# A decoder layer on one core: a rebuilt opening, warming matmuls on a constant tile, and another split of the inner slots

## The edit

Twelve float32 matmuls on a tile of ones go ahead of the first projection on TensorE. The constants and the inputs x are loaded in more pieces, the cosines and sines ahead of the slot weights. The low part of the first value and gate weights moves from GpSimd to VectorE. The inner slots no longer pass through a raw copy: ScalarE writes the high part straight from PSUM, and VectorE makes the low part from PSUM in one instruction over 64 partitions, while the low part of the slot weights takes two of 32. The second and third chunk of the inner slots move from the opening into the steps of units 0 and 1, and the input's last half is split on ScalarE and GpSimd. The reciprocal of unit 0 moves behind its causal scores. The diff is cut to its core:

```diff
@@ sync engine: loads
                 sp.dma_start(raw_tiles[:, :, W_K], by_tile[:, :, W_K]).then_inc(ld_w, 16)
+                sp.dma_start(con[:, C_COS:C_TRI], consts[:, C_COS:C_TRI]).then_inc(ld_cos, 16)
                 sp.dma_start(ws1_raw, ws1).then_inc(ld_ws1, 16)
                 sp.dma_start(raw_tiles[:, :, W_VG], by_tile[:, :, W_VG]).then_inc(ld_wv0, 16)
                 sp.dma_start(wraw[:, W_S:W_END], w_pairs[0][:, W_S:W_END]).then_inc(ld_wv0, 16)
-                sp.dma_start(con[:, :], consts).then_inc(ld_con, 16)
-                sp.dma_start(xraw[:, :, T:B * T], x_feat[:, :, T:B * T]).then_inc(ld_xr, 16)
+                sp.dma_start(con[:, C_TRI:C_END], consts[:, C_TRI:C_END]).then_inc(ld_con, 16)
+                sp.dma_start(xraw[:, :, T:2 * T], x_feat[:, :, T:2 * T]).then_inc(ld_x1, 16)
+                sp.dma_start(xraw[:, :, 2 * T:B * T], x_feat[:, :, 2 * T:B * T]).then_inc(ld_xr, 16)
...
                 sp.wait_ge(x_ok, 2)
-                sp.wait_ge(s1_ok, 4)
-                sp.wait_ge(s1_last, 2)
+                sp.wait_ge(xr_ok, 1)
                 sp.dma_start(ctxf[:, :, :, :], ctx_feat).then_inc(ld_tail, 16)
@@ tensor engine
                 def slot_inner(c):
 
+                    if c == 2:
+                        pe.wait_ge(s1_ok, 2)
                     bank, t = S1_CHUNKS[c]
...
+                pe.wait_ge(warm, 1)
+                for n in range(WARM):
+                    pe.matmul(ps[:, 5, 0:P], val[:, 0, 0, 0:P], val[:, 0, 1, 0:P], start=True, stop=True)
 
                 pe.wait_ge(x_ok, 1)
                 project_q(0)
                 project_k(0)
                 pe.wait_ge(ws1_ok, 1)
                 slot_inner(0)
-
-                pe.wait_ge(ld_con, 16)
                 for tt in range(TT):
                     project_vg(0, tt)
-                pe.wait_ge(s1_ok, 2)
+                pe.wait_ge(s1_ok, 1)
                 slots(0)
-                scores(0)
-
-                pe.wait_ge(x_ok, 2)
-                pe.wait_ge(s1_full, 1)
-                slot_inner(1)
-                slot_inner(2)
+                pe.wait_ge(ld_con, 16)
...
                 def step(u):
-                    if u > 0:
-                        scores(u)
+                    scores(u)
+                    if u == 0:
+                        pe.wait_ge(x_ok, 2)
+                    elif u == 1:
+                        pe.wait_ge(xr_ok, 1)
                     project_q(u + 1)
-                    if u == 0:
-                        pe.wait_ge(s1_full, 2)
+                    if u < 2:
+                        slot_inner(u + 1)
                     slot_scores(u)
                     project_k(u + 1)
                     turn_scores(u)
-                    if u == 0:
-                        pe.wait_ge(s1_ok, 4)
+                    if u < 2:
+                        pe.wait_ge(s1_ok, u + 2)
                     slots(u + 1)
@@ scalar engine
-                def inner_full(c):
+                def inner_high(c):
 
                     bank, t = S1_CHUNKS[c]
                     act.wait_ge(s1_mm, c + 1)
-                    act.activation(s1_raw[:, t], ps[:, bank, 0:t.stop - t.start], ACT.Identity,
-                                   bias=con[:, C_ONECOL:C_ONECOL + 1]).then_inc(s1_full, 1)
+                    act.activation(s1[:, t], ps[:, bank, 0:t.stop - t.start], ACT.Identity,
+                                   bias=con[:, C_ONECOL:C_ONECOL + 1]).then_inc(s1_hi, 1)
...
                 copy(ws1h, ws1_raw).then_inc(ws1_hi, 1)
+                swap_q(0)
                 act.wait_ge(ld_wv0, 32)
                 split_vg(0)
                 split_ws2(0)
-                swap_q(0)
+                act.wait_ge(ld_con, 16)
+                inner_high(0)
                 swap_k(0)
-                act.wait_ge(ld_con, 16)
-                inner_full(0)
-                act.wait_ge(s1_full, 1)
-                copy(s1[:, 0:T], s1_raw[:, 0:T]).then_inc(s1_cp, 1)
+                act.wait_ge(ld_x1, 16)
+                copy(xh[:, :, T:2 * T], xraw[:, :, T:2 * T]).then_inc(x_hi, 1)
+                for tt in range(TT):
+                    gate_tanh(0, tt)
+                    values(0, tt)
+                exp_slots(0)
                 act.wait_ge(ld_xr, 16)
-                copy(xh[:, :, T:B * T], xraw[:, :, T:B * T]).then_inc(x_hi, 1)
...
+                copy(xh[:, :, 2 * T:B * T], xraw[:, :, 2 * T:B * T]).then_inc(xr_hi, 1)
...
                     off_diagonal(u)
-                    if u == 0:
-                        inner_full(1)
-                        inner_full(2)
-                        act.wait_ge(s1_full, 3)
-                        copy(s1[:, T:B * T], s1_raw[:, T:B * T]).then_inc(s1_cp, 1)
-                    else:
+                    if u > 0:
                         gate_tanh(u, 1)
...
                     swap_q(u + 1)
+                    if u < 2:
+                        inner_high(u + 1)
@@ vector engine
                 def low_ws2(p):
 
                     ve.wait_ge(ws_hi, p + 1)
-                    ve.tensor_tensor(ws2[64:128, :], wraw[64:128, W_S:W_END], ws2[64:128, :].bitcast(F32), ALU.subtract).then_inc(w_s, 1)
...
                     for q in (32, 96):
-                        ve.tensor_tensor(s1[q:q + 32, t], s1_raw[q:q + 32, t], s1[q:q + 32, t].bitcast(F32), ALU.subtract).then_inc(done, 1)
+                        ins = ve.tensor_tensor(ws2[q:q + 32, :], wraw[q:q + 32, W_S:W_END], ws2[q:q + 32, :].bitcast(F32), ALU.subtract)
+                    ins.then_inc(w_s, 1)
+
+                def low_inner(c):
+
+                    bank, t = S1_CHUNKS[c]
+                    ve.wait_ge(s1_hi, c + 1)
+                    ve.scalar_tensor_tensor(out=s1[64:128, t], in0=ps[64:128, bank, 0:t.stop - t.start], scalar=con[64:128, C_ONECOL:C_ONECOL + 1],
+                                            in1=s1[64:128, t].bitcast(F32), op0=ALU.add, op1=ALU.subtract).then_inc(s1_ok, 1)
...
+                ve.memset(val[:, 0, :, 0:P], 1.0).then_inc(warm, 1)
                 ve.wait_ge(ld_xf, 16)
...
-                ve.wait_ge(ld_con, 16)
+                ve.wait_ge(ld_cos, 16)
                 times_cos(0, ps_q, qcos, pe_q, po_qr, ve_qcos)
                 times_cos(0, ps_k, kcos, pe_k, po_kr, ve_kcos)
+                ve.wait_ge(wv_hi, 1)
+                low_part(W_VG).then_inc(w_vg, 1)
+                low_inner(0)
                 low_ws2(0)
-                low_inner(slice(0, T), 1, s1_ok)
                 ve.wait_ge(x_hi, 1)
-                low_x(slice(T, B * T))
+                low_x(slice(T, 2 * T))
                 gates(0, 0)
                 clip(0)
                 gates(0, 1)
                 cumulate(0)
-                inverse_sums(0)
...
                     causal_scores(u)
                     if u == 0:
-                        low_inner(slice(2 * T, B * T), 2, s1_last)
+                        inverse_sums(0)
...
                     times_cos(u + 1, ps_q, qcos, pe_q, po_qr, ve_qcos)
+                    if u < 2:
+                        low_inner(u + 1)
                     scaled_scores(u)
@@ gpsimd
-                low_vg(0)
-                po.wait_ge(ld_con, 16)
+                po.wait_ge(ld_cos, 16)
                 q_times_sin(0)
                 rotate_q(0)
                 rotate_k(0)
+                po.wait_ge(xr_hi, 1)
+                po.tensor_tensor(xl[:, :, 2 * T:B * T], xraw[:, :, 2 * T:B * T], xh[:, :, 2 * T:B * T].bitcast(F32), ALU.subtract).then_inc(xr_ok, 1)
...
                     if u == 0:
-
-                        po.wait_ge(s1_cp, 2)
-                        for i, q in enumerate((32, 96)):
-                            t = slice(T, 2 * T)
-                            po.tensor_tensor(s1[q:q + 32, t], s1_raw[q:q + 32, t], s1[q:q + 32, t].bitcast(F32), ALU.subtract).then_inc(s1_ok, 1)
-                            po.wait_ge(s1_ok, 3 + i)
-                    else:
+                    if u > 0:
                         inverse_root(u - 1)
```

More of the change, by code:

```diff
@@ L167, in decoder_layer @@
         ld_wq0, ld_wv0 = sem("ld_wq0"), sem("ld_wv0")
-        ld_xr, ld_mask = sem("ld_xr"), sem("ld_mask")
+        ld_x1, ld_xr, ld_mask, ld_cos = (sem("ld_" + n) for n in ("x1", "xr", "mask", "cos"))
         wq_hi, wk_hi, wv_hi, ws_hi, wo_scaled, wo_hi = (
@@ L173, in decoder_layer @@
         gn_ok, x0_hi, x_hi, x_ok = sem("gn_ok"), sem("x0_hi"), sem("x_hi"), sem("x_ok")
-        ws1_hi, ws1_ok, s1_mm, s1_full, s1_ok = (sem(n) for n in ("ws1_hi", "ws1_ok", "s1_mm", "s1_full", "s1_ok"))
-        s1_cp, s1_last = sem("s1_cp"), sem("s1_last")
+        ws1_hi, ws1_ok, s1_mm, s1_hi, s1_ok = (sem(n) for n in ("ws1_hi", "ws1_ok", "s1_mm", "s1_hi", "s1_ok"))
+        warm, xr_hi, xr_ok = sem("warm"), sem("xr_hi"), sem("xr_ok")
         pe_q, pe_k, pe_s, pe_vg, pe_a, pe_p, pe_okt, pe_qet, pe_w2, pe_o, pe_ogt, pe_wo = (
@@ L208, in decoder_layer @@
         xraw = ctxf[:, 0:2, :, :].rearrange("p b k s -> p (b k s)").rearrange("p (k t) -> p k t", k=KT)
```

(42 more changed lines are left out.)

## The program it belongs to

```python
q = rope((hs @ Wq.T).reshape(B, T, H, DK)); k = rope((hs @ Wk.T).reshape(B, T, H, DK))   # 16 heads of 128
v = (hs @ Wv.T).reshape(B, T, H, DV);       g = (hs @ Wg.T).reshape(B, T, H, DV)
s = clip(hs @ Ws1.T @ Ws2.T + bs2, -CLAMP, CLAMP)             # slots: rank 16 inside, 64 slots per head
z = cumlogsumexp(s, over time); es = exp(s); enz = exp(-z)
A = where(causal, q k^T * scale, 0)
ok = enz * (A @ es);  qv = softmax(ok)
W2 = where(causal, (qv * enz) @ es^T, 0);  o = W2 @ v
out = (rmsnorm(o) * g_norm_weight * g * sigmoid(g)) @ Wo.T
x = layernorm(x + out)                                        # B = 4, T = 256, D = 256
```

## Baseline

| what | value |
|---|---|
| median of 3 runs | 531.03 us |
| the profiled execution's own time | 531.46 us |
| its span | 529.7 us |
| TensorE matmul busy | 507.3 us (96%) |
| VectorE busy | 426.3 us (80%) |
| ScalarE busy | 308.0 us (58%) |
| GpSimd busy | 268.4 us (51%) |
| TensorE's share of the chain that ended last | 90% |

### One profiled run, no edit

The page is one execution under the profiler, slowest core; times in us unless marked ns, Lnnn a source line. Parts: engine busy times, 40 slices in busy tenths (PEclk is TensorE's granted clock), DMA queues, the critical chain, the costliest instruction groups (busy, mean ns, idle before and its releaser), DMA issues.

```text
span 529.7 us, 10737 instructions
## 1 busy us (share of the span) xinstructions
PE 507.3 (96%) x3602; PEld 444.8 (84%) x3602; DVE 426.3 (80%) x876; ACT 308.0 (58%) x845; POOL 268.4 (51%) x216
## 2 busy tenths in 40 slices
PE   4699999999999999999999999999999989899996
PEld 4578888888888888888888888888888857889895
DVE  3868888898988888888888888888888977767675
ACT  4555756575657565656665666566656543536533
POOL 2445755575548454845484557455745535112011
PEclk9989999999999999999999999999999999899999
DMA  8183020002000200010011001000000020000001
GB/s 279 74 344 160 1 85 2 21 1 85 1 21 1 87 1 20 11 77 21 2 29 57 21 2 61 24 22 2 1 1 2 0 80 1 1 1 22 20 1 40
DMA packets 5733, 22.31 MB, mean 42 GB/s; under 512 B 560, under 2 KB 1840, under 8 KB 4144
## 3 DMA queue, kind: packets, MB, share of 16 engines
q1 hardware_dynamic: 5680, 21.64, 11.4%
HBM read 20.59 MB, written 1.05 MB: 41 GB/s over the span
## 4 chain that ended last, share of the span: by engine, by line
PE 90%; DVE 3%; issue 1%; ACT 0%; POOL 0%; POOLq 0%; DVEq 0%; ACTq 0%
PE ps L278 52%; PE ps L333 5%; PE ps L366 4%; PE ps L343 3%; PE ps L380 3%; PE ps L382 3%; PE ps L381 3%; PE ps L473 3%; PE ps L389 3%; PE ps L334 3%; PE ps L450 2%; PE ps L367 1%; PE ps L357 1%; PE ps L345 1%; PE ps L351 1%
## 5 line engine op out<-in xcount | busy, mean ns | idle before, releaser
L1230 POOL TENSOR_TENSOR rot<-rot,con 128x512 f32<-128x512 f32 x64 | 82.0, 1281 | 75.4 <-ACT rot L591 71.6
L591 ACT ACTIVATE rot<-ps 64x512 f32<-64x512 f32 x128 | 76.0, 594 | 47.6 <-DVE rot L850 46.1
L278 PE MATMUL ps<-xh,wh 128*128 128x256 f32 x256 | 79.7, 311 | 6.7 <-DVE wl L938 6.7
L278 PE MATMUL ps<-xl,wh 128*128 128x256 f32 x256 | 73.7, 288 | 0.0
L278 PE MATMUL ps<-xh,wl 128*128 128x256 f32 x256 | 73.7, 288 | 0.0
L1251 POOL TENSOR_TENSOR rstd<-ss,con 128x4 f32<-128x4 f32 x32 | 32.6, 1019 | 79.8 <-DVE ss L912 79.8
L642 ACT ACTIVATE sq<-ps 128x512 f32<-128x512 f32 x32 | 19.1, 598 | 77.8 <-PE ps L382 77.8
L278 PEld LDWEIGHTS ps<-xh,wh 128*128 128x128 f32 x256 | 50.1, 196 | 12.2 <-issue 12.1
L881 DVE RECIPROCAL enzT<-cum 128x256 f32<-128x256 f32 x32 | 56.1, 1753 | 1.1
L278 PE MATMUL ps<-wh,xh 128*128 128x512 f32 x128 | 55.4, 433 | 0.0
L617 ACT ACTIVATE ee<-ps,nmx 128x64 f32<-128x64 f32 x128 | 38.5, 312 | 22.9 <-DVE nmx L893 22.7
(11 more groups left out here) (142 smaller groups left out, 1467.9 us busy)
## 6 DMA issues: line engine op xcount, KB each, us to landing
wraw<-w_pairs SPq DMA_DIRECT2D x7, 1088.0 KB, 4.9
woraw<-wo_pairs SPq DMA_DIRECT2D x8, 256.0 KB, 2.7
ctxf<-ctx_feat SPq DMA_DIRECT2D x1, 2048.0 KB, 7.7
ctxt<-ctx_tok SPq DMA_DIRECT2D x1, 2048.0 KB, 12.2
acc<-x_tok SPq DMA_DIRECT2D x1, 1024.0 KB, 9.1
w1raw<-w SPq DMA_DIRECT2D x1, 1024.0 KB, 13.5
rot<-w SPq DMA_DIRECT2D x1, 1024.0 KB, 4.8
ctxf<-x_feat SPq DMA_DIRECT2D x1, 768.0 KB, 7.8
```

The lines of the kernel that those rows point to most:

```text
L278: mm = pe.matmul(o, a, b, start=first and n == 0, stop=last and n == len(ops) - 1)
L591: return act.activation(o, i, ACT.Copy)
L1230: po.tensor_tensor(heads(dst[:, :]), heads(src[:, :]), sin2, ALU.mult).then_inc(done, 1)
```

## On the chip

New time over old: 1.0037, so close to no change.

The changed kernel takes 532.63 us (median of 14 runs, 532.17 to 535.24), the kernel before 530.72 us (median of 14, 529.65 to 532.37). The ratio is 1.0037, with a 95% interval from 1.0024 to 1.0050: 1.9 us slower, where 3.4 us faster had been forecast. The execution that was profiled took 535.24 us, with a span of 533.5 us. It is the slowest of the 14, in good part by its end: from the scores of the last unit on it took 103.8 us, where the profile of before took 102.2.

A forecast was written before the change was run, and what follows sets the result against it. TensorE was taken to bound the kernel after its start, its chain of waits 90% matmuls. Unit 1 starting 4.8 us earlier, less 1.4 us of moved inner slots, gave about 3.4 us: 527.6 us, range 525.0 to 530.2.

The forecast's parts named there:

- The warming gives the half-rate loss back, but TensorE then stands from about 10.2 to 13 us: Opening: warming matmuls recover about 2.8 us lost by 30 slow first matmuls, but TensorE then waits for low value and gate weights.
- The scores of unit 0 come forward by about 1.5 us: Opening: values start where they did; unit 0's scores come 1.5 us or so earlier, as VectorE splits inner slots once from PSUM.
- The reciprocal behind the causal scores is worth 2 us: Unit 0: the 1.75 us reciprocal on VectorE no longer precedes the causal scores TensorE waits for, a gain of 2 us.
- The low inner slots, ahead of the scaled scores, make a new wait of some 2 us: Before unit 1: its low inner slots stand before the scaled scores behind q's swap, a new wait of some 2 us.
- Unit 1 starts near 32 us, 4.8 earlier: End of the opening: unit 1's scores, at 36.77 us before, start near 32; less the moved 1.4, about 3.4 us gained.
- the strongest other side: Both new pauses drop the clock and doubled low slot weights delay every pair: 533 us; slower by over 0.3% had chance 0.06.
- 1.4 us of inner slots move from the opening into unit 1: Unit 1: about 1.4 us of inner slots moved there from the opening, subtracted from the 4.8 us gain.
- The doubled low slot weights: Each pair of heads: VectorE's doubled low slot weights delay every pair; part of the 533 us case, no size of its own.

## Afterwards

### Why the prediction was wrong

The main cause: the change did save time in the opening, but it placed what it moved so that TensorE lost it again at once (the scores of unit 2 start at 49.84 us, before at 49.85), and it slowed every pair of heads by a part that has nothing to do with the opening. Three losses were shown by runs. Two new pauses of TensorE, each followed by a fall of its clock in the profiled execution, cost 1.7 us by the falls alone: with idle matmuls in both pauses, which only keep the clock up, the kernel took 530.95 us in place of 532.63. The third chunk of the inner slots, moved into unit 1, cost 2.1 us there: moved with its split into the second pause it brought unit 1 from 15.22 to 13.04 us, and the time from 530.95 to 529.57. And the low slot weights in two VectorE instructions cost 1.5 us: put alone into the kernel before, they raised the time from 530.73 to 532.21, 1.0 us of it in the units that end a pair.

With the opening even, 1.3 of the 1.9 us between the two kernels lie at the pair ends; the other 0.6 us was not located. That the falls are not a matter of the profiled executions alone is seen in the clock of all runs: the mean granted clock was 0.992 in the changed kernel (14 runs), 0.9945 in the kernel before (34 runs) and 0.996 with both pauses filled (12 runs).

Point by point:

- **The warming gives the half-rate loss back, but TensorE then stands from about 10.2 to 13 us.** Right. The 30 first matmuls sped up from the 1.2 GHz level to the 2.4 GHz level at 7.3 us, and TensorE waited from 10.6 to 13.05 for the low value weights, where the values had begun at 13.04 before. So as this kernel stands the warming bought nothing: it made the wait longer, and the clock fell behind it; without the warming the kernel took 532.68 us, with it 532.63. The Trainium skill, page "TensorE: Matmul & The Clock Gate", section "What's actually happening", says that "the default state is throttled, and activity releases the throttle"; the trace agrees, with 0.211 us for 256 columns in the first matmuls of the kernel before and 0.12 once matmuls had run. The column of the granted clock does not show this: it stands at 1.00 in the stretch from 7.5 to 10 us of the kernel before, where the matmuls were slow.
- **The scores of unit 0 come forward by about 1.5 us.** Mis-sized: 0.45 us. Behind the pause for the low value weights the granted clock fell to 0.50 and the values took 4.55 us; with the pause filled the scores came forward by 1.56 us (16.73 against 18.29). The sum held the pause and not the fall behind it.
- **The reciprocal behind the causal scores is worth 2 us.** Right: the wait of 2.29 us for these scores is gone, and the slot scores of unit 0 began at 21.44 in place of 25.89, the rest of that gain coming from the chunk that moved away (1.4 us) and the earlier scores.
- **The low inner slots, ahead of the scaled scores, make a new wait of some 2 us.** Right in size, 2.33 us. But again the clock fell behind it (0.57 in the mean of the next stretch), which the sum left out; the fall cost 1.3 us in the rows between the wait and unit 1. With the chunk split earlier, so that both were gone, the kernel took 530.56 us.
- **Unit 1 starts near 32 us, 4.8 earlier.** The step that failed. It started at 34.62, 2.15 earlier; with the clock held up in both pauses it started at 32.81, and without the second wait at 31.81. The fall of the clock behind a pause had been read in the profile of before and counted as a gain when that pause went, but the two pauses that the same text forecast were not charged with one. These falls stood only in the sentence on the strongest other side. The terms that the forecast names also add up to 4.4 us and not to 4.8: gained are 1.5 us at the scores of unit 0, 2 by the reciprocal, 1.5 by the clock and 1.4 by the inner slots that leave the opening, and lost are 2 by the new wait.
- **1.4 us of inner slots move from the opening into unit 1.** The mechanism was right and the size short: 2.1 us (15.22 against 13.08). The six matmuls take 1.47 us. Of the other 0.7, the trace names 0.19 and 0.25 us as waits for VectorE, where TensorE waits for nothing in that unit once the chunk and its split are gone; the rest is not told apart. In the kernel before this chunk had been free: it ran from 20.6 to 22.0 us, ahead of the wait for the causal scores.
- **The doubled low slot weights.** Named only as part of the strongest other side, without a price in the sum. The trace of before had the row to price it: 290 ns over 64 partitions. Two instructions of 32 partitions take 288 ns each. They stand on the path from VectorE's cosine product of q over ScalarE's swap to TensorE's slots in each unit that ends a pair; at the end of the fourth pair, with two instructions in the kernel before, 0.21 of the added 0.29 us reached TensorE. The seven units went from 91.25 to 92.56 us in the changed kernel, back to 91.36 with one instruction, and from 91.25 to 92.24 when the kernel before got two. The Trainium skill, page "VectorE: DVE Perf Modes", section "Why `tensor_reduce` can't reduce along partition axis", describes the partitions as independent lanes along which the engine streams the free dimension; the trace agrees, as half the partitions saved 2 ns of 290.

So the strongest other side, which put the end at 533 us by the two falls and the low slot weights, was close to what came (532.63), and with the prices that the trace of before had it belonged in the sum. Of the 5.0 us between forecast and result the falls account for 1.7, the third chunk's surplus for 0.7 and the low slot weights for 1.0 to 1.5; the rest, some 1.1 to 1.6 us, is spread, 0.8 of it over unit 0, which with the clock held up still ended at 32.81 and not at 32. Whether all three repairs add up in one kernel was not tried.

### What to carry to other kernels

Charge each pause of TensorE that a change makes with the fall of the clock that may follow it, not only with its own length, when the profile of before already shows such a fall. Work that is moved out of an opening is free only if it lands in another pause; in a stretch where TensorE is busy throughout, it costs its length and the waits that it pushes on others. A small instruction that is doubled in a loop must be looked up on the path of that loop, since splitting by partitions did not make the parts shorter here (288 ns over 32 partitions, 290 over 64).

### What the hardware showed beyond what was expected

The same pause does not always bring the clock down. In the changed kernel TensorE waited 2.47 us for the low value weights, and the granted clock fell behind that. In the profiled execution with the low slot weights in one instruction it waited 2.47 us there too, and the clock stayed at 1.00 from 10 to 25 us; with the second chunk split early it fell again, at a pause of 2.74 us. The end of the kernel has pauses too, and the profiled executions differ in what follows them. In the changed kernel the stretches were

```profile
436.00:444.00 8.00, 6.18 (x28) 4.08 (x27) 5.58 (x18) 3.39 (x14) 3.02 (x2) 0.80 0.00 1
...
452.00:460.00 8.00, 6.07 (x29) 4.33 (x28) 7.03 (x18) 2.02 (x5) 3.00 (x2) 0.87 0.01 2
460.00:468.00 8.00, 8.00 (x61) 7.87 (x61) 4.66 (x12) 5.65 (x13) 0.69 (x1) 0.92 0.00 0
```

with two falls of the clock; before there was one (0.79 from 452 to 460 us), and with the pauses of the opening filled none in these stretches. The instructions there are the same in all eight kernels of this study. From the last unit's scores to the end of the span their profiles took 100.9 to 101.2 us where no fall came (three), 102.2 to 102.6 with one (four) and 103.8 with two (one): about 1.3 us for each fall, an estimate from these eight. It goes the same way in whole runs. Of 34 runs of the kernel before, the ten at a mean granted clock of 0.998 or more took 529.42 us in the median, the seventeen at 0.991 to 0.993 took 531.25. So most of the 2 to 3 us by which runs of one kernel differ goes with the number of such falls; why an execution has more or fewer was not tested.
